# Split transport of v and gates, position 0 on GpSimd, and rows by ScalarE in a vision-transformer block

## The chip, the cores and the metric

One NeuronCore of a Trainium2 chip. The metric is the device time of one execution in microseconds, median over the runs. The core's engines are TensorE (PE), VectorE (DVE), ScalarE (ACT), GpSimd (POOL) and SyncE (SP), the last of which here only issues DMAs.

## The reference, cut to what matters

64 images of 3 x 96 x 96 are cut into 36 patches each; with D = 192 channels, three layers follow (all in float32):

```python
z0  = concat([cls, patches @ proj_w.T + proj_b], axis=1) + pos_embedding     # 64 x 37 x 192
u   = layernorm(z0)
z   = (u @ W_lin.T + b_lin).T                        # 576 channels: two gates, one v
z   = causal_conv3(z) + conv_b                       # taps at positions l, l-1, l-2
v   = z[v part] + u.T
h   = h_param * (exp(alphas * t) + win_b);  h = h / sum(abs(h), channels' order axis)
for i in range(2):
    v = v + softmax(z[gate i], over channels) * (long_conv(h[i], v) + v * Bmat[i])
x   = z0 + v.T + v.T @ W_out.T + b_out
out = x + tree_ffn(layernorm(x))                     # 21 nodes, one path of a tree for each token
```

Position 0 of every image holds the class token, the same in all images, so its projection is computed once. It reaches positions 1 and 2 of every image through the two older taps of the short convolution; in the kernel's counting, where patches start at 0, those are columns 0 and 1.

## The kernel before, in words

The 2304 patches lie in 19 tiles of 126 rows (plus row 0 for the class token). Tiles 0 to 15 form four steps of 4, tiles 16 to 18 the fifth (`STEPS`, step number g, `LAST` = 4, `DVE_SCALES` = 16). Pairs of tiles hold 7 images.

**First stage (to about 117 us).** For each tile TensorE embeds (L1020), VectorE normalises (L763), TensorE transposes (L1033) and projects the step in five chunks of channels (`in_project`, L1054; chunk c of step g). ScalarE takes a chunk out of PSUM with the youngest tap (`last_tap`, L626). VectorE's `first_taps` adds the middle tap (L777), then `kz`, the class token's share for columns 0 and 1 (L781, shown as L737, where the helper stands), then the oldest tap (L782). TensorE turns gates (`turn_gates`, L1068) and v (`turn_v`, L1077) back to rows; VectorE takes maxima (L787) and adds u to v (`v_tokens`, L793 and L737); ScalarE takes exponentials (L645) with their sums; VectorE inverts the sums (L799), and GpSimd scales the gates (`softmax_scale`, L574), for tiles 16 to 18 VectorE (L863). The last step takes its chunks in the order 3, 4, 0, 1, 2 (v first).

**Transport.** Rows must move to partitions (group of channels, position). That goes through DRAM: a tile's rows are written and read back in another order into `VG`, by SP in program order. Pairs 0 to 4 travel as `token_rows` (v and both gates, 2304 bytes a row, read in pieces of 768 bytes): SP writes pair p when GpSimd and VectorE are done with it, and then reads pair p-1 (L392). From `SPLIT` = 10 on, tiles travel in two parts, `v_rows` (256-byte pieces on the read) and `gate_rows` (512-byte pieces). Gates of tiles 12 to 15 are written and read by GpSimd's queue (L380, L392). Reads are three DMAs each, one for each group of channels. A staging slot is free again once its write has landed (`slot_free`, L347).

**Second stage (116 to 151 us).** After a warm-up product (L1004), TensorE mixes positions with a Toeplitz matrix (L1145), 16 blocks of 8 channels, 8 for each order; it waits for all v and pair reads. VectorE multiplies each block with its gate and adds it to v (L910, L912, shown as L737), and waits for all gates first. TensorE then runs a warm-up of two products and turns the result (`v_turn`, L1163) behind VectorE's last addition.

**Third stage (from 151 us).** Projection of pairs (L1175, L1176), residuals and moments on VectorE, the tree's path for lots of tiles (`walk`), turn of coefficients (`c_turn`, L1186), the copies by ScalarE (`c_evac`, L701), and `tree_out` (L1201) for each pair. A pair in `ACT_ROWS` gets its residual by an identity product on TensorE (L1200) and a copy by ScalarE (`row_evac`, L712); a pair in `DVE_ROWS` by an addition on VectorE (`rows_out`). SP writes pairs 0 to 9 to the output in order (L534).

## Time and profile before

| | before |
|---|---|
| median of 3 runs | 192.64 us (192.63 to 194.04) |
| profiled execution | 193.84 us |
| its span, first to last instruction | 191.7 us |
| mean granted TensorE clock | 0.971 |
| busy PE / PEld / DVE / ACT / POOL | 169.4 / 135.9 / 126.5 / 79.4 / 49.2 us |
| DMA | 26.88 MB, 140 GB/s mean |
| chain that ended last | PE 43%, DVE 25%, ACT 13%, DMA 9%, issue 5% |

Times in the rows are microseconds from the start of the span, mean durations nanoseconds. A row of a timeline gives start, duration, engine, line, operation, what it writes and reads, the count of merged instructions, and in brackets the idle time before it with what ended it. PEld is TensorE's weight load; SPq and POOLq are DMA issues. A float32 product is two passes, so two MATMUL rows.

### The profile page before, as it was taken

The page shows a single profiled execution, that of the slowest core. Times are in us where ns is not written, and L with a number is a line of the kernel's source. Part 1 is how long each engine was busy: PE and PEld are TensorE (multiplying, and loading weights), DVE is VectorE, ACT ScalarE, POOL GpSimd, SP SyncE. Part 2 cuts the span into 40 slices and gives each one's busy share as a digit, 9 for nine tenths or more (in the row PEclk, how much of TensorE's full clock was granted, in tenths as well). Part 3 has the DMA queues.
Part 4 walks back from the last instruction along what each step waited for, and adds up shares of the span by engine and source line. Part 5 has one row for each costly group of instructions (what it writes and reads, how often), then busy time and mean ns, then how long its engine had stood idle before and what let it go on. Part 6 is the DMA issues. An engine that isn't in the chain of part 4 may idle for free.

```text
span 191.7 us, 2899 instructions
## 1 busy us (share of the span) xinstructions
PE 169.4 (88%) x924; PEld 135.9 (71%) x924; DVE 126.5 (66%) x380; ACT 79.4 (41%) x221; POOL 49.2 (26%) x76
## 2 busy tenths in 40 slices
PE   7799969999999999998787479999999789969880
PEld 2699836675877577734466367999999478859780
DVE  4274523766688768879998956307999625666940
ACT  2100021248964696464762831000000289997320
POOL 7502020002003371356353670400000003435100
PEclk9999988999999999999999975999999999999999
DMA  6999589987750425627858999870000000000076
GB/s 213 362 391 404 183 180 189 152 189 193 198 198 8 111 92 150 129 69 179 201 129 220 238 231 286 189 122 1 0 3 0 0 2 0 3 0 0 7 179 208
DMA packets 19622, 26.88 MB, mean 140 GB/s; under 512 B 5370, under 2 KB 14562, under 8 KB 19275
## 3 DMA queue, kind: packets, MB, share of 16 engines
q1 hardware_dynamic: 18808, 24.59, 47.3%
q0 software_dynamic: 656, 1.73, 3.5%
q10 hardware_dynamic: 144, 0.39, 0.8%
q8 instruction: 7, 0.11, 0.3%
q14 instruction: 7, 0.06, 0.1%
HBM read 19.39 MB, written 7.31 MB: 139 GB/s over the span
## 4 chain that ended last, share of the span: by engine, by line
PE 43%; DVE 25%; ACT 13%; DMA 9%; issue 5%; SPq 1%; POOL 1%; DVEq 0%; ACTq 0%; POOLq 0%
PE bank L1020 17%; PE bank L1054 13%; DVE zc L737 6%; ACT zc L687 5%; DMA VG<-gate_rows 4%; DMA xbuf<-in_xT 3%; DVE toep_sb L737 3%; DVE zc L777 3%; DVE VG L737 3%; PE bank L1201 3%; DVE nmax L787 2%; DMA gate_rows<-xbuf 2%; DVE zc L782 2%; PE bank L1175 2%; PE bank L1068 1%
## 5 line engine op out<-in xcount | busy, mean ns | idle before, releaser
L1145 PEld LDWEIGHTS bank<-VG,toep_sb 111*111 111x111 f32 x256 | 32.2, 184 | 2.3 <-issue 1.5
L1145 PE MATMUL bank<-VG,toep_sb 111*111 111x128 f32 (+1 forms) x256 | 33.2, 295 | 0.0
L687 ACT COPY zc<-bank 64x144 f32<-64x144 f32 (+1 forms) x54 | 14.1, 262 | 37.4 <-PE bank L1163 36.1
L574 POOL TENSOR_SCALAR stage<-stage,rsum 127x192 f32<-127x192 f32 x24 | 18.0, 764 | 35.0 <-DVE rsum L799 35.0
L1054 PE MATMUL bank<-uTA,wlinA_sb 128*128 128x504 f32 (+5 forms) x50 | 24.7, 577 | 1.2 <-ACT uTB L611 0.7
L626 ACT ACTIVATE zc<-bank,convw_sb 128x504 f32<-128x504 f32 (+5 forms) x25 | 18.1, 733 | 16.6 <-PE bank L1054 16.6
L1054 PE MATMUL bank<-uTB,wlinB_sb 128*128 128x504 f32 (+5 forms) x50 | 24.1, 565 | 0.0
L777 DVE SCALAR_TENSOR_TENSOR zc<-bank,convw_sb,zc 128x490 f32<-128x490 f32 (+3 forms) x25 | 16.9, 677 | 7.5 <-ACT zc L626 7.5
L1020 PEld LDWEIGHTS bank<-wproj_sb,VG 128*127 128x127 f32 x120 | 19.7, 190 | 2.5 <-issue 2.5
L1020 PE MATMUL bank<-wproj_sb,VG 128*127 128x192 f32 x120 | 21.0, 327 | 0.4 <-DVE h L737 0.4
L1020 PE MATMUL bank<-wproj_sb,xbuf 128*127 128x192 f32 x108 | 20.0, 338 | 1.2 <-DMA xbuf<-in_xT 1.2
L1020 PEld LDWEIGHTS bank<-wproj_sb,xbuf 128*127 128x127 f32 x108 | 18.4, 197 | 3.2 <-issue 1.7
L645 ACT ACTIVATE stage<-bank,nmax 127x192 f32<-127x192 f32 x28 | 11.4, 416 | 14.1 <-DVE nmax L787 14.1
L1054 PEld LDWEIGHTS bank<-uTB,wlinB_sb 128*128 128x128 f32 (+1 forms) x50 | 9.4, 188 | 10.8 <-issue 10.2
L737 DVE TENSOR_TENSOR h<-bank,h 127x384 f32<-127x384 f32 (+1 forms) x16 | 8.3, 530 | 13.1 <-PE bank L1176 10.4
L737 DVE TENSOR_TENSOR zc<-bank,VG 111x512 f32<-111x512 f32 x16 | 10.9, 684 | 8.9 <-DMA VG<-gate_rows 8.9
L782 DVE SCALAR_TENSOR_TENSOR zc<-bank,convw_sb,zc 128x476 f32<-128x476 f32 (+3 forms) x25 | 16.6, 662 | 0.0
L595 POOL TENSOR_SCALAR vareps<-mv 127x2 f32<-127x2 f32 (+1 forms) x10 | 2.4, 237 | 47.5 <-ACT u L707 38.1
L1175 PE MATMUL bank<-woutA_sb,zc 128*127 128x214 f32 x38 | 10.7, 363 | 4.0 <-ACT zc L687 3.9
L1068 PE MATMUL bank<-ident_sb,zc 128*127 128x128 f32 x57 | 9.5, 285 | 5.1 <-ACT stage L645 2.4
L1068 PEld LDWEIGHTS bank<-ident_sb,zc 128*127 128x127 f32 x57 | 8.1, 192 | 7.5 <-issue 4.2
L610 ACT COPY uTA<-bank 128x253 f32<-128x253 f32 (+2 forms) x10 | 3.6, 356 | 19.9 <-PE bank L1037 19.9
(111 smaller groups left out, 273.4 us busy)
## 6 DMA issues: line engine op xcount, KB each, us to landing
VG<-in_xT SPq DMA_DIRECT2D x10, 381.0 KB, 9.5
xbuf<-in_xT SPq DMA_DIRECT2D x8, 381.0 KB, 16.6
token_rows<-stage SPq DMA_DIRECT2D x5, 567.0 KB
VG<-token_rows SPq DMA_DIRECT2D x15, 189.0 KB
toep_sb<-filter_rows SPq DMA_DIRECT2D x3, 660.8 KB
out_rows<-h SPq DMA_DIRECT2D x9, 189.0 KB
toep_sb<-filter_rows SPq DMA_DIRECT2D x3, 327.8 KB
strip_sb<-filter_rows SPq DMA_DIRECT2D x3, 327.8 KB
```

Source lines behind the costliest of these rows:

```text
L574: ins = nc.gpsimd.tensor_scalar(s, s, rsum[:, t, i:i + 1], None, ALU.mult)
L626: nc.scalar.activation(zc[0:m, g % 2, ch, cols], z_bank(n)[0:m, cols], ACT.Identity, bias=convw_sb[0:m, ch, 3:4], scale=convw_sb[0:m, ch, ...
L645: nc.scalar.activation(gates(t)[:, :, i, :], xs_bank(t)[0:ROWS, i * D:(i + 1) * D].rearrange("p (g d) -> p g d", g=GROUPS), ACT.Exp, bias= ...
L687: nc.scalar.copy(to, src[:, g, :, 1:]).then_inc(vT_copied, 1)
L737: return nc.vector.tensor_tensor(o, a, b, op)
L777: nc.vector.scalar_tensor_tensor(dst[:, :, 1:], src[:, :, 0:PATCHES - 1], convw_sb[0:m, ch, 1:2], dst[:, :, 1:], ALU.mult, ALU.add).then_i ...
L782: nc.vector.scalar_tensor_tensor(dst[:, :, 2:], src[:, :, 0:PATCHES - 2], convw_sb[0:m, ch, 0:1], dst[:, :, 2:], ALU.mult, ALU.add).then_i ...
L1020: ins = mm(tok_bank(t)[0:ROWS, 0:D], images(t)[:, c * ROWS:(c + 1) * ROWS], wproj_sb[:, c, :], start=(c == 0), stop=(c == KCH - 1))
L1054: ins = mm(z_bank(n)[0:m, cols], w[0:rows, c0:c0 + m], src[0:rows, g % 2, cols], start=a, stop=not a)
L1068: ins = nc.tensor.transpose(xs_bank(t)[0:ROWS, c * 128:(c + 1) * 128], zc[:, g % 2, c, rows_of(t)], ident_sb[:, :])
L1145: ins = mm(y_block(n)[:, :, j:j + wide], toep[i][:, d, :], V3[:, :, d:d + wide], start=True, stop=True)
L1175: mm(dst, vTA[s % 2][:, cols], woutA_sb[:, :], start=True, stop=False)
```

## The change

- `SPLIT` goes from 10 to 8: pair 4 (tiles 8 and 9) no longer travels in `token_rows`. From tile 8 on, v and gates travel apart. v of tiles 8 to 11 is one write and one read of 14 images, gates of tiles 8, 9 and of 10, 11 are two writes and one read.
- For pairs 0 to 3 SP reads pair p right after its own write, so it waits there until that write has landed.
- Tiles 16 and 17 find their slots free by the v write of tiles 8 to 11 and the gates' write of tiles 8 and 9.
- The addition for columns 0 and 1 leaves `first_taps` and becomes `position_0` on GpSimd, 25 of them (28 elements a partition, in the last step 16), in one order with the scalings: in chunk c of step g first this addition, then the scalings of step g-1 that belong to it. TensorE's turns wait for it by a new semaphore.
- `ACT_ROWS` gets pairs 0 and 2 too, `DVE_ROWS` loses them: two more identity products for each on TensorE, two more copies by ScalarE ahead of its third copy of coefficients.

```diff
--- before.py
+++ after.py
@@ -53,7 +53,7 @@
 USLOTS = 3 * BATCH
 STEPS = [list(range(t, min(t + BATCH, TILES))) for t in range(0, TILES, BATCH)]
 WIDE = 1 + BATCH * HALF_ROWS
-SPLIT = 3 * BATCH - 2
+SPLIT = 2 * BATCH
 GSEQ = GROUPS * SEQ
 PITCH = 2 * SEQ
 
@@ -240,9 +240,10 @@
         zero_written = sem("zero_written")
         pairs_in = sem("pairs_in")
         v_written = [sem(f"v_written{k}") for k in range(3)]
-        g_written = [sem(f"g_written{k}") for k in range(3)]
+        g_written = [sem(f"g_written{k}") for k in range(4)]
         v_in, g_in = sem("v_in"), sem("g_in")
         pool_in = sem("pool_in")
+        kz_added = sem("kz_added")
         kz_ready = sem("kz_ready")
         env_exp = sem("env_exp")
         filt_step = sem("filt_step")
@@ -348,8 +349,11 @@
             if t // BATCH == LAST - 1 or t == TILES - 1:
 
                 queue.wait_ge(tok_ready, TILES)
+            elif t >= DVE_SCALES:
+                queue.wait_ge(v_written[2], 16)
+                queue.wait_ge(g_written[3], 16)
             elif t >= BATCH:
-                p = (t - BATCH * (1 if t < 3 * BATCH else 2)) // 2
+                p = (t - BATCH) // 2
                 queue.wait_ge(written[p], 16)
                 if p == 0:
                     queue.wait_ge(zero_written, 16)
@@ -422,8 +426,8 @@
         TURNED = {7: [0, 1]}
         ROWS_AT = {8: [0, 1], 9: [2, 3]}
 
-        ACT_ROWS = [1, 3, 5, 7]
-        DVE_ROWS = [0, 2, 4, 6, 8, 9]
+        ACT_ROWS = [0, 1, 2, 3, 5, 7]
+        DVE_ROWS = [4, 6, 8, 9]
 
         def rows_done(queue, p):
             if p in ACT_ROWS:
@@ -499,30 +503,31 @@
                 write_pair(sp, p)
                 if p == 0:
                     write_zero(sp)
-                else:
-                    read_pair(sp, p - 1)
+                read_pair(sp, p)
                 if p == 1:
                     read_zero(sp)
 
             split, image = SPLIT // 2 * PAIR_IMAGES, DVE_SCALES // 2 * PAIR_IMAGES
-            sp.wait_ge(vtok_ready, SPLIT + 2)
-            to_memory(sp, v_rows, SPLIT, 2, 0, v_written[2])
-            read_pair(sp, SPLIT // 2 - 1)
+            sp.wait_ge(gate_ready, SPLIT + 2)
+            to_memory(sp, gate_rows, SPLIT, 2, D, g_written[3])
+            sp.wait_ge(vtok_ready, SPLIT + BATCH)
+            to_memory(sp, v_rows, SPLIT, BATCH, 0, v_written[2])
+            sp.wait_ge(v_written[2], 16)
+            from_memory(sp, v_rows, split, 2 * PAIR_IMAGES, 0, v_in)
             sp.wait_ge(vtok_ready, DVE_SCALES)
-            to_memory(sp, v_rows, SPLIT + 2, BATCH, 0, v_written[0])
-            sp.wait_ge(v_written[2], 16)
-            from_memory(sp, v_rows, split, PAIR_IMAGES, 0, v_in)
+            to_memory(sp, v_rows, SPLIT + BATCH, BATCH, 0, v_written[0])
             sp.wait_ge(vtok_ready, TILES)
             to_memory(sp, v_rows, DVE_SCALES, 2, 0, v_written[1])
             to_memory(sp, v_rows, TILES - 1, 1, 0, v_written[1])
-            sp.wait_ge(gate_ready, SPLIT + 2)
-            to_memory(sp, gate_rows, SPLIT, 2, D, g_written[2])
+            sp.wait_ge(gate_ready, SPLIT + BATCH)
+            to_memory(sp, gate_rows, SPLIT + 2, 2, D, g_written[2])
             sp.wait_ge(v_written[0], 16)
             from_memory(sp, v_rows, image - 2 * PAIR_IMAGES, 2 * PAIR_IMAGES, 0, v_in)
             sp.wait_ge(v_written[1], 16 * 2)
             from_memory(sp, v_rows, image, IMAGES - image, 0, v_in)
+            sp.wait_ge(g_written[3], 16)
             sp.wait_ge(g_written[2], 16)
-            from_memory(sp, gate_rows, split, PAIR_IMAGES, 1, g_in)
+            from_memory(sp, gate_rows, split, 2 * PAIR_IMAGES, 1, g_in)
             sp.wait_ge(gate_last, TILES - DVE_SCALES)
             to_memory(sp, gate_rows, DVE_SCALES, 2, D, g_written[1])
             to_memory(sp, gate_rows, TILES - 1, 1, D, g_written[1])
@@ -574,17 +579,28 @@
                     ins = nc.gpsimd.tensor_scalar(s, s, rsum[:, t, i:i + 1], None, ALU.mult)
                 ins.then_inc(gate_ready, 1)
 
+            def position_0(g, c):
+
+                n = len(ZCH) * g + c
+                ch, (cols, imgs) = order(g, c), columns(g)
+                m = ZCH[ch][1]
+                pool.wait_ge(tap1_ready, n + 1)
+                pool.wait_ge(kz_ready, min(n + 1, len(ZCH)))
+                dst = zc[0:m, g % 2, ch, 1:cols.stop].rearrange("p (b l) -> p b l", l=PATCHES)[:, :, 0:2]
+                nc.gpsimd.tensor_tensor(dst, dst, kz[0:m, ch, :].unsqueeze(1).broadcast_to([m, imgs, 2]),
+                                        ALU.add).then_inc(kz_added, 1)
+
             for g in range(len(STEPS)):
-                if STEPS[g][0] < DVE_SCALES:
-                    for t in STEPS[g]:
-
-                        if g + 3 < len(STEPS) and t == STEPS[g][len(STEPS[g + 3]) - 1]:
-                            rsqrt(g + 3, mv_ready, ve_ready, rstd_ready)
+                for c in range(len(ZCH)):
+                    position_0(g, c)
+                    for t in back(g - 1, c - 1):
+                        if g + 2 < len(STEPS) and t == STEPS[g - 1][len(STEPS[g + 2]) - 1]:
+                            rsqrt(g + 2, mv_ready, ve_ready, rstd_ready)
                         softmax_scale(t)
             pool.wait_ge(gate_ready, DVE_SCALES)
-            to_memory(pool, gate_rows, SPLIT + 2, BATCH, D, g_written[0])
+            to_memory(pool, gate_rows, SPLIT + BATCH, BATCH, D, g_written[0])
             pool.wait_ge(g_written[0], 16)
-            from_memory(pool, gate_rows, (SPLIT + 2) // 2 * PAIR_IMAGES, 2 * PAIR_IMAGES, 1, pool_in)
+            from_memory(pool, gate_rows, (SPLIT + BATCH) // 2 * PAIR_IMAGES, 2 * PAIR_IMAGES, 1, pool_in)
             for p, ts in enumerate(PAIRS):
                 pool.wait_ge(mv2_ready, p + 1)
                 if len(ts) == 2:
@@ -722,8 +738,8 @@
                 for k, part in WALKS.get(p - 1, []):
                     if part == 1:
                         gelu(k)
-            row_evac(1)
-            row_evac(3)
+            for p in range(4):
+                row_evac(p)
             c_evac(2)
             gelu(2)
             c_evac(3)
@@ -777,8 +793,6 @@
                 nc.vector.scalar_tensor_tensor(dst[:, :, 1:], src[:, :, 0:PATCHES - 1], convw_sb[0:m, ch, 1:2],
                                                dst[:, :, 1:], ALU.mult, ALU.add).then_inc(tap1_ready, 1)
                 dve.wait_ge(tap1_ready, n + 1)
-                dve.wait_ge(kz_ready, min(n + 1, len(ZCH)))
-                tt(dst[:, :, 0:2], dst[:, :, 0:2], kz[0:m, ch, :].unsqueeze(1).broadcast_to([m, imgs, 2]), ALU.add)
                 nc.vector.scalar_tensor_tensor(dst[:, :, 2:], src[:, :, 0:PATCHES - 2], convw_sb[0:m, ch, 0:1],
                                                dst[:, :, 2:], ALU.mult, ALU.add).then_inc(zc_ready, 1)
 
@@ -986,12 +1000,9 @@
                 residual(p)
                 for k, part in WALKS.get(p, []):
                     walk(k, part)
-            walk(2, 0)
-            walk(2, 1)
-            rows_out(0)
-            walk(2, 2)
-            walk(2, 3)
-            for p in DVE_ROWS[1:]:
+            for part in range(4):
+                walk(2, part)
+            for p in DVE_ROWS:
                 rows_out(p)
 
         @block.tensor
@@ -1061,6 +1072,7 @@
                 g = t // BATCH
 
                 pe.wait_ge(zc_ready, len(ZCH) * (g + 1))
+                pe.wait_ge(kz_added, len(ZCH) * (g + 1))
                 if t >= 2:
 
                     pe.wait_ge(exp_ready, 2 * (t - 1))
@@ -1072,6 +1084,7 @@
             def turn_v(t):
                 g = t // BATCH
                 pe.wait_ge(zc_ready, len(ZCH) * g + (2 if g == LAST else len(ZCH)))
+                pe.wait_ge(kz_added, len(ZCH) * g + (2 if g == LAST else len(ZCH)))
                 if t >= 2:
                     pe.wait_ge(vtok_ready, t - 1)
                 nc.tensor.transpose(v_bank(t)[0:ROWS, 0:128], zc[:, g % 2, 3, rows_of(t)], ident_sb[:, :])
```

## Rows read from the trace of the kernel before

**Rows 1.** The page, 40 slices of 4.8 us: PE and DMA busy tenths.

```profile
PE   7799969999999999998787479999999789969880
...
DMA  6999589987750425627858999870000000000076
```

**Rows 2.** Timeline of DVE, then of PE, 76 to 104 us.

```profile
88.00 0.39 DVE L737 TENSOR_TENSOR zc<-zc,kz 128x28 f32<-128x28 f32 x1
...
92.57 0.19 DVE L737 TENSOR_TENSOR zc<-zc,kz 128x28 f32<-128x28 f32 x1
92.67 0.71 DVE L782 SCALAR_TENSOR_TENSOR zc<-bank,convw_sb,zc 128x476 f32<-128x476 f32 x1
...
102.57 0.35 PE L1077 MATMUL bank<-ident_sb,zc 128*127 128x128 f32 x1 [0.90 <-DVE xbuf L737]
```

**Rows 3.** POOL: groups by line and form, then its timeline.

```profile
L558 POOL TENSOR_TENSOR rstd<-vareps,neghalf 127x4 f32<-127x4 f32 x4 | 4.2, 1044 | 0.3
...
L555 POOL TENSOR_SCALAR vareps<-mv 127x4 f32<-127x4 f32 x4 | 0.9, 230 | 35.2 <-DVE mv L753 35.2
...
99.43 2.98 POOL L574 TENSOR_SCALAR stage<-stage,rsum 127x192 f32<-127x192 f32 x4 [1.65 <-DVE rsum L799]
106.30 3.10 POOL L574 TENSOR_SCALAR xbuf<-xbuf,rsum 127x192 f32<-127x192 f32 x4 [3.89 <-DVE rsum L799]
```

**Rows 4.** Chain of waits in order of time: start, us, what.

```profile
109.95 0.60 PE bank L1068 x3
...
117.03 0.62 DVE xbuf L863 x2
...
118.02 3.90 DMA gate_rows<-xbuf
...
122.73 7.35 DMA VG<-gate_rows
...
130.29 0.70 DVE zc L737
```

**Rows 5.** Timeline of SP's DMA issues, 60 to 131 us.

```profile
98.21 1.97 SPq L392 DMA_DIRECT2D VG<-token_rows  x3
...
110.19 3.36 SPq L392 DMA_DIRECT2D VG<-v_rows  x6
```

**Rows 6.** Windows (last: PEclk, DMA share, GB/s), then packets 113:114 and 115.5:116.

```profile
116.00:118.00 2.00, 2.00 (x8) 1.59 (x8) 1.09 (x5) 0.80 (x4) 0.00 (x0) 0.50 0.89 312
...
124.00:126.00 2.00, 2.00 (x18) 1.95 (x17) 0.00 (x0) 0.00 (x0) 0.00 (x0) 1.00 1.04 184
...
DMA packets 704, 0.18 MB, mean 175 GB/s; under 512 B 704, under 2 KB 704, under 8 KB 704
...
DMA packets 183, 0.14 MB, mean 286 GB/s; under 512 B 28, under 2 KB 168, under 8 KB 183
```

**Rows 7.** Timeline of PEld at 116 us, of PE at 149 to 152.

```profile
116.41 1.72 PEld L1145 LDWEIGHTS bank<-VG,toep_sb 111*111 111x111 f32 x8 [1.48 <-issue]
...
149.44 1.90 PE L1004 MATMUL bank<-wproj_sb 128*128 128x512 f32 x4
151.68 0.89 PE L1163 MATMUL bank<-ident_sb,toep_sb 111*128 111x111 f32 x7 [0.34 <-DVE toep_sb L737]
```

**Rows 8.** Timeline of PE, 166 to 180 us.

```profile
177.81 0.49 PE L1200 MATMUL bank<-h,ident_sb 127*127 127x192 f32 x2
...
179.63 0.61 PE L1186 MATMUL bank<-ident_sb,toep_sb 127*21 127x127 f32 x4 [0.36 <-DVE toep_sb L978]
```

**Rows 9.** Timeline of DVE and SP at the end, then a window there.

```profile
186.11 0.82 DVE L737 TENSOR_TENSOR h<-bank,h 127x384 f32<-127x384 f32 x2 [1.40 <-PE bank L1201]
...
181.21 0.34 SPq L534 DMA_DIRECT2D out_rows<-h  x1
...
187.50 1.21 SPq L534 DMA_DIRECT2D out_rows<-h  x2
...
190.00:191.00 1.00, 0.00 (x0) 0.00 (x0) 0.00 (x0) 0.00 (x0) 0.00 (x0) 0.95 0.42 140
```

## The prediction, made before the changed kernel was run

> **What bounds the kernel now.** I read the page's forty slices first: TensorE is full up to about 85 us, and the DMA engines nearly so from 100 to 129 us and again at the very end [rows 1]. Up to 80 us TensorE's own work is the length (the chain of waits shows little else there), so nothing taken from VectorE there shortens anything. Then the chain in order of time: from 87 us it runs through VectorE, which has hardly a gap, and from 109.95 us through three equal rounds, one for each of tiles 16, 17, 18 (turn, maxima, exponentials, reciprocal, scaling), the last of which ends at 117.65. The write of the last gates follows (landed 3.90 us after issue), then their read (7.35 us), and at 130.29 VectorE begins sixteen mixing blocks [rows 4]. From 151.68 us the output stage runs on TensorE, ScalarE and VectorE, and the output queue ends it, nearly 5 us behind the last arithmetic [rows 7, 9]. So three places count: the lead into the last gates (87 to 117 us), the mixing (116 to 151), the tail.
>
> **Position 0 off VectorE.** The add holds VectorE for 0.10 us (92.57 to 92.67); one of the 25, at 88.00, is 0.39 long in place of 0.19 and holds it for some 0.3 [rows 2]. In steps 0 to 2 (15 of the 25) that is hidden under TensorE. Step 3 gives 0.3 + 4 x 0.10 = 0.7 us, so VectorE is 0.7 us ahead at 99 us; five more in step 4 could bring 1.2.
>
> **The same on GpSimd.** No row shows a plain two-input add there. From below it is bounded by the smallest arithmetic, 0.23 us for four elements; from above by the power of four elements, 1.04 us, which has two inputs as well but is dearer per element [rows 3]. Four scalings of 192 elements take 2.98 us, 0.745 each, so an element costs (0.745 - 0.23)/188 = 2.7 ns; with twice that for two inputs, the 16 elements of step 4 make 0.23 + 0.09 = 0.32. I take c = 0.30 us, by the small row, which it is nearest to. A price by itself: the Trainium skill, GPSIMD Engine Reference, section 3.1, measures 4497 ns for such an add over 2048 elements, 2.2 ns each; by it c would be an estimated 0.27 and the sum 0.1 us better. No run here shows that price.
>
> What matters is the queue. GpSimd scales tiles 10 and 11 from 99.43 to 102.41 [rows 3]. In the new order the first two adds of step 4 stand behind them, and TensorE's turns of v for tiles 16 to 18 wait for these adds (behind those turns: VectorE's v additions, the maxima of tile 12, all the rest of step 4). With VectorE 0.7 us ahead the scaling runs from 98.7 to 101.7, the two adds end at 101.7 + 2c = 102.3; before, the turn of tile 16 began at 102.57 [rows 2]. Gain there 0.3 us, not 0.9. Next, scaling 12 starts 0.3 before 106.30 [rows 3], at 106.0; plus 1.5, plus c, plus 1.5 for tile 13, plus c is 109.6, when the turn of tile 16's gates may start; it started at 109.95 [rows 4]. So the lead gains 0.35 to 0.4 us; with another c it changes by four times the difference: 0.65 at c = 0.23, a loss of 2.6 at c = 1.04. The three rounds behind keep their 7.7 us, and the last gates are written at 117.3.
>
> **The travel.** Before, pair 3 was read behind the write of pair 4, at 98.21, pair 4 later still, and v of tiles 12 to 18 from 110.19 on [rows 5]. After, pair 3 is read behind its own write, some 94 to 97 us, where the engines had room [rows 1]. v of tiles 8 to 11 is written at 97.5 and read at 102, v of 12 to 18 is read at about 106.5 to 109, then the gates of 8 to 11, then the last ones. The bytes are the same; one set of 768-byte pieces becomes 256 + 512. At full engines 704 pieces under 512 B passed from 113 to 114 us, 175 GB/s; the 512-byte reads of 124 to 126 us moved at 184 GB/s [rows 6]. Time goes by bytes, so I add nothing for the split. The Trainium skill, DMA: Bandwidth & Descriptors, Specifications, wants at least 512 B a piece for the full rate. If a piece of 256 cost as much as one of 512, the 756 added would take an estimated 1 us more; the row speaks against it, and it would raise the chance of the third rival below by a little.
>
> SP's pauses: each read waits some 3.5 us for its write to land. Behind the read of pair 2 stands the write of pair 3 (90.2); that wait, from 84.5 to 88, and 2 us of issue end just before. Costed at nothing; if it slips, up to 1 us of the slack below goes. VectorE's v addition for tile 16 now waits for the v write of tiles 8 to 11. Two writes of 378 KB from 97.2 and 97.5, 0.8 us to the first bytes, 2.5 us at 300 GB/s, 1 us to the signal: landed at 101.8. The addition would start at 102.8, so 1 us covers it.
>
> At 118 us there remain GpSimd's read (756 KB), the last write and the last read (432 KB each): 1.6 MB at some 215 GB/s, 7.5 us. Gates are in by about 127; the bound is 130.1 - 0.4 = 129.7, if nothing of the backlog goes.
>
> **What is late next.** VectorE's sixteen blocks take from 130.29 to 151.64, 1.334 us each. TensorE has nearly no room: its first block starts at 116.41, its last passes end at 149.44, the warm-up follows (1.90), and the next real work starts at 151.68 after 0.34 us of waiting for VectorE [rows 7]. With gates before 129, TensorE bounds this stage, and the gain is its own shift plus 0.34. The shift is 0.4 from the lead and 0.2 from v: the last 28 small pieces pass from 115.5 to 116 [rows 6], and at 116.41 the weight load ends 1.48 us of idleness [rows 7]. v will be in near 112, so the warm-up alone holds TensorE there. That may be half a microsecond earlier, but at a granted clock of 0.50 (1.2 GHz) [rows 6], so I count 0.2. Middle: 0.4 + 0.2 + 0.34 = 0.95 us. If gates come no earlier than 129.7: 0.4.
>
> **The tail.** Pairs 0 and 2 by ScalarE cost TensorE two identity products each, 0.33 us for the two passes of one (177.81 to 178.14) [rows 8]: 1.3 us. They stand ahead of the turn of coefficients at 179.63, which waited 0.36 us for VectorE. VectorE's coefficients come 0.65 later too, since pair 9's projection stands behind pair 0's products. So the turn is 1.3 - 0.36 = 0.94 us late, and everything behind it: the last rows, ready at 186.11 + 0.82 = 186.93, will be ready at 187.87. ScalarE's two copies lie in its idle time. VectorE's two additions fewer take nothing off this path. But the first outputs start at about 177.1 instead of 181.21, so the first four pairs (0.76 MB) are out of the queue. The last output, ready at 186.93, was the second of the two issues between 187.50 and 188.71, begun about 188.1; data ended near 190.5, the span at 191.7 [rows 9]. After: ready 187.9, issued at once, 0.4 of issue, 0.8 to the first bytes, 0.35 of data, 1.1 to the end: 190.55, a gain of 1.1 us. Bounds: with the old 4.77 us from ready row to end, a loss of 0.94; with 2.3 us, a gain of 1.5.
>
> Sum, against the profiled span of 191.7 us (that execution took 193.84, 2.1 outside the span, and is 1.2 above the median of 192.64): 0.95 + 1.1 = 2.05 us less, a span of 189.65, and 190.6 on the median.
>
> **Rivals.**
> - **The output queue doesn't set the end.** TensorE's 0.94 us then comes in full and eats the middle's 0.95: 192.6. For it: each identity product stands on the chain. Against: a row ready at 186.93 and issued 1.2 us later.
> - **GpSimd becomes the bound of step 4**, at the adds behind the scalings of 10/11 and of 13. Even c = 0.30 takes back 0.8 of the 1.2 us. At c = 0.81 the whole gain is gone (2.05 = 4 x 0.51), at 1.04 the time is 193.6, and from 1.3 on it is slower by over 1%. For it: the power's 1.04 us; against: the plain 0.23.
> - **The backlog stays**, because seven more images of gates stand ahead of the last ones: gates in at 129.7, middle 0.4, time 191.1.
> - **GpSimd is no bound**: c of 0.23 or less, or it starts the scalings earlier; lead 0.7 to 1.2, time 190.3 to 189.8.
>
> **How the numbers follow.** About 1%, 1.9 us, is what a measurement of this kernel can tell from no change. Chances: forecast 0.47; output queue not the end 0.17; GpSimd the bound (c over 0.5) 0.10; backlog 0.11; GpSimd no bound 0.15. The forecast's own range, 190.1 to 191.2, lies across the 1% line of 190.7, somewhat over half of it below: 0.29, plus 0.15, plus 0.02 where two terms are better at once, 0.46 for faster. Slower by over 1% needs c of 1.3, or 0.8 together with the first rival: 0.06. Same: 0.48. The range of 189.4 to 192.7 takes in the first, third and fourth rival and leaves out a dear GpSimd add.
>
> **What would show it.** The adds as GpSimd rows of 0.25 to 0.35 us; the turn of tile 16's gates near 109.6; v complete near 112; last gates in before 129, and VectorE waiting for TensorE in the last blocks; the output stage from 150.7; the first output before 178, and less than 3 us from the last ready row to the end. Wrong would be adds over 0.5 us, gates after 129, or 4 us and more behind the last row.

## The result: slower by 1.5%, and the profile after

The changed kernel takes 1.0151 times as long as the one before, with a 95% interval of 1.0092 to 1.0211. The medians of four executions each are 196.22 us after and 193.34 us before, those of the three of each that the ratio counts 195.81 and 192.64, where the prediction had 190.6 against 192.64. A second set of runs of the same changed kernel gave 1.0113 (1.003 to 1.0195). Executions over 1.5% longer than the fastest of their kernel are left out of every ratio here, and the profiles of four variants (position 0 alone, all but the travel, the pairs one behind, the last read held back) are of such executions. The profiled execution took 195.81 us with a span of 194.0, against 193.84 and 191.7 before.

The page after, part 2, the span in forty slices of 4.85 us, to be held against [rows 1]:

```profile
PE   7799969999999999999769399997999489969992
...
PEclk9999999999999999999996957999999969999999
DMA  5999579987750665337558795970000000000444
```

The DMA line now falls to 0.5 between two full slices ("8795970", at 102 to 136 us) where [rows 1] shows the engines nearly full all the way. The chain that ended last, in order of time (start, duration, what):

```profile
109.02 0.61 PE bank L1080 x3
...
116.12 0.62 DVE xbuf L877 x2
116.75 0.31 SPq L384
117.11 3.68 DMA gate_rows<-xbuf
...
121.59 10.26 DMA VG<-gate_rows
132.07 0.70 DVE zc L753
```

The places are those of [rows 4]. The arithmetic ahead of the last gates ends at 116.74 in place of 117.65; their write lands 3.68 us after issue (3.90 before); but the read that the mixing waits for takes 10.26 us where it took 7.35. VectorE starts mixing at 132.07, not 130.29. SP's queue and GpSimd's, the transfers of this stretch (start, duration of issuing, what, idle before):

```profile
100.10 1.29 SPq L396 DMA_DIRECT2D VG<-v_rows  x3
101.43 0.46 SPq L384 DMA_DIRECT2D v_rows<-xbuf  x1
...
105.83 4.27 SPq L396 DMA_DIRECT2D VG<-v_rows  x6
110.21 2.06 SPq L396 DMA_DIRECT2D VG<-gate_rows  x3
116.75 0.31 SPq L384 DMA_DIRECT2D gate_rows<-stage  x1
117.11 0.41 SPq L384 DMA_DIRECT2D gate_rows<-xbuf  x1
120.80 1.21 SPq L396 DMA_DIRECT2D VG<-gate_rows  x3
```
```profile
97.35 2.98 POOL L579 TENSOR_SCALAR stage<-stage,rsum 127x192 f32<-127x192 f32 x4 [0.67 <-DVE rsum L813]
100.30 0.38 POOL L590 TENSOR_TENSOR zc<-zc,kz 128x16 f32<-128x16 f32 x2
...
112.48 0.94 POOL L384 DMA_DIRECT2D gate_rows<-xbuf  x1 [0.30 <-POOL xbuf L579]
119.81 2.25 POOL L396 DMA_DIRECT2D VG<-gate_rows  x3 [6.40 <-DMA gate_rows<-xbuf]
```

GpSimd issues its write of 756 KB at 112.48, behind the 756 KB of gates for tiles 8 to 11 that SP has just asked for, and can issue its read of the same bytes only 7.33 us later; before, the two were 6.16 apart. SP's last read follows 0.99 us behind GpSimd's read, where it was 2.38. The page's windows of that stretch (window, length, PEclk, DMA share, GB/s) show that the engines are not simply full:

```profile
108.00:110.00 2.00, 1.00 0.60 143
110.00:112.00 2.00, 1.00 0.90 148
...
118.00:120.00 2.00, 0.78 0.74 279
120.00:122.00 2.00, 1.00 0.30 36
122.00:124.00 2.00, 1.00 0.99 156
124.00:126.00 2.00, 1.00 1.21 159
126.00:128.00 2.00, 1.00 1.01 105
```

Between 120 and 122 us they stand nearly idle, since both reads had waited for their writes; after that they are busy at 105 to 159 GB/s, where [rows 6] has 184.

TensorE (same columns as the queues):

```profile
100.78 0.35 PE L1090 MATMUL bank<-ident_sb,zc 128*127 128x128 f32 x1 [1.20 <-POOL zc L590]
...
102.31 1.24 PE L1065 MATMUL bank<-uTA,wlinA_sb 128*128 128x288 f32 x2
103.35 1.17 PE L1065 MATMUL bank<-uTB,wlinB_sb 128*128 128x288 f32 x2
...
133.64 16.13 PE L1158 MATMUL bank<-VG,toep_sb 111*111 111x128 f32 x128 [0.98 <-DVE VG L753]
149.59 1.90 PE L1015 MATMUL bank<-wproj_sb 128*128 128x512 f32 x4
153.46 0.88 PE L1176 MATMUL bank<-ident_sb,toep_sb 111*128 111x111 f32 x7 [1.97 <-DVE toep_sb L753]
156.08 0.79 PE L1188 MATMUL bank<-woutA_sb,zc 128*127 128x214 f32 x2 [1.74 <-ACT zc L703]
```

It waits 1.20 us for GpSimd's adds, then 0.98 and 1.97 us for VectorE's mixing blocks; before, the waits in these places were 0.90 us for VectorE [rows 2] and, ahead of the output stage, 0.34 [rows 7]. Behind the first and behind the last of these waits the granted clock falls to the 1.2 GHz level (window, length, PE busy, PEclk, DMA share, GB/s):

```profile
102.00:104.00 2.00, 2.00 (x6) 0.50 0.94 233
...
156.00:158.00 2.00, 1.92 (x6) 0.60 0.01 4
158.00:160.00 2.00, 2.00 (x9) 0.54 0.00 0
```

**Where the 2.3 us of span went**, from the two profiles. The stretch up to 78 us is 1.46 us shorter after, which I take for no effect of the change: the profiled execution of before had a granted clock of 0.52 at 27 to 29 us and this one had full clock. That explains it in part only, as the kernel before with SP's read (below) had full clock there too and is 0.35 us ahead at this point. From there to the write of the last gates the lead is 0.55 us longer (-0.91 in place of the -1.46 that it starts with); the low clock at 102 us lies in this stretch. From that write's issue to the first mixing block: 130.29 - 117.66 = 12.63 before, 132.07 - 116.75 = 15.32 after, +2.69. VectorE's sixteen blocks: as before. From the output stage's start to the last ready row: 186.93 - 151.68 = 35.25 before, 191.05 - 153.46 = 37.59 after (the row's end is 190.23 + 0.82), +2.34. From there to the end of the span 4.77 before, 2.95 after, -1.82. The sum is -1.46 + 0.55 + 2.69 + 2.34 - 1.82 = +2.3.

### The profile page after: what moved, and what is told of

Same layout as the page of the kernel before. It is cut to its first block, busy times and chain, and to the rows that moved or that the text cites. A ratio compares the mean times of both kernels' runs of the same rounds, so it can differ in the third digit from the quotient of the medians.

```text
span 194.0 us, 2914 instructions
## 1 busy us (share of the span) xinstructions
PE 172.2 (89%) x932; PEld 139.5 (72%) x932; DVE 123.3 (64%) x353; ACT 80.5 (41%) x223; POOL 54.6 (28%) x101
## 3 DMA queue, kind: packets, MB, share of 16 engines
q0 software_dynamic: 656, 1.73, 4.0%
## 4 chain that ended last, share of the span: by engine, by line
PE 49%; DVE 19%; ACT 11%; DMA 11%; issue 4%; POOL 2%; SPq 1%; DVEq 0%; ACTq 0%; POOLq 0%
PE bank L1031 17%; PE bank L1065 16%; ACT zc L703 5%; DMA VG<-gate_rows 5%; DVE zc L753 5%; DMA xbuf<-in_xT 3%; PE bank L1214 3%; DVE toep_sb L753 3%; DVE VG L753 3%; PE bank L1080 3%; PE bank L1213 2%; DMA gate_rows<-xbuf 2%; PE bank L1188 2%; ACT stage L661 2%; PE bank L1189 2%
## 5 line engine op out<-in xcount | busy, mean ns | idle before, releaser
L1158 PEld LDWEIGHTS bank<-VG,toep_sb 111*111 111x111 f32 x256 | 32.9, 187 | 3.0 <-issue 2.2
L1158 PE MATMUL bank<-VG,toep_sb 111*111 111x128 f32 (+1 forms) x256 | 33.8, 298 | 1.0 <-DVE VG L753 1.0
L1065 PE MATMUL bank<-uTA,wlinA_sb 128*128 128x504 f32 (+5 forms) x50 | 24.4, 571 | 1.0 <-ACT uTB L627 0.7
L1065 PE MATMUL bank<-uTB,wlinB_sb 128*128 128x504 f32 (+5 forms) x50 | 23.9, 560 | 0.0
L753 DVE TENSOR_TENSOR zc<-bank,VG 111x512 f32<-111x512 f32 x16 | 10.9, 684 | 11.6 <-DMA VG<-gate_rows 11.6
L753 DVE TENSOR_TENSOR h<-bank,h 127x384 f32<-127x384 f32 (+1 forms) x14 | 7.3, 527 | 15.7 <-PE bank L1189 12.6
L1065 PEld LDWEIGHTS bank<-uTB,wlinB_sb 128*128 128x128 f32 (+1 forms) x50 | 9.4, 188 | 10.4 <-issue 9.6
L661 ACT ACTIVATE stage<-bank,nmax 127x192 f32<-127x192 f32 x28 | 11.4, 417 | 12.9 <-DVE nmax L801 12.9
L1188 PE MATMUL bank<-woutA_sb,zc 128*127 128x214 f32 x38 | 11.4, 383 | 3.9 <-ACT zc L703 3.8
L590 POOL TENSOR_TENSOR zc<-zc,kz 128x28 f32<-128x28 f32 (+3 forms) x25 | 5.5, 232 | 26.6 <-DVE zc L793 26.6
```

What stands on the lines that cost most here:

```text
L661: nc.scalar.activation(gates(t)[:, :, i, :], xs_bank(t)[0:ROWS, i * D:(i + 1) * D].rearrange("p (g d) -> p g d", g=GROUPS), ACT.Exp, bias= ...
L753: return nc.vector.tensor_tensor(o, a, b, op)
L1065: ins = mm(z_bank(n)[0:m, cols], w[0:rows, c0:c0 + m], src[0:rows, g % 2, cols], start=a, stop=not a)
L1158: ins = mm(y_block(n)[:, :, j:j + wide], toep[i][:, d, :], V3[:, :, d:d + wide], start=True, stop=True)
L1188: mm(dst, vTA[s % 2][:, cols], woutA_sb[:, :], start=True, stop=False)
```

## The experiments

The first theory was that the travel costs, at the last gates' read; the rivals were GpSimd's adds and the rows given to ScalarE. The changes of one kernel against the other are given as the lines that differ.

**The same kernel again.** 

> The changed kernel once more, to have its time beside its parts on the same chip. Its first profile showed the last gates' read landing 10.3 us after issue (7.35 before), a stage of mixing that VectorE started at 132.07, and a granted clock near 0.6 when the output stage began. Theory TRAVEL (the read of the last gates lands late because of how the transfers now meet): the read takes over 9 us again and the time is 1.5 to 3 us above before. Theory ROWS (TensorE's added identity products set the loss): the last row is ready about 1 us later counted from the start of the output stage, the time 1 us above before whatever the read does. Theory CLOCK (no part of it costs, a clock level in one stretch of TensorE decides run by run): times spread over 3 us and overlap those of before.

1.0113 (1.003 to 1.0195). Its profile has the same long gate transport: GpSimd's read 8.10 us behind its write, SP's last read 0.99 behind that, mixing 11.98 behind GpSimd's read. That pattern is not one execution's, and neither is the low clock at the start of the output stage (0.50 from 156 to 158 us). The low clock at 102 us does not come back: behind the same wait of 1.20 us the clock stays at 1.00 here, and GpSimd's write comes earlier.

```profile
102.20 0.69 PE L1065 MATMUL bank<-uTA,wlinA_sb 128*128 128x288 f32 x2
111.64 0.94 POOL L384 DMA_DIRECT2D gate_rows<-xbuf  x1 [0.30 <-POOL xbuf L579]
```

**The rows alone** (on the kernel before).

```diff
-        ACT_ROWS = [1, 3, 5, 7]
-        DVE_ROWS = [0, 2, 4, 6, 8, 9]
+        ACT_ROWS = [0, 1, 2, 3, 5, 7]
+        DVE_ROWS = [4, 6, 8, 9]
```

> The kernel before with only the rows of pairs 0 and 2 moved to ScalarE. Theory ROWS: 1 us slower than before, or more (1.3 us of products on TensorE's path less 0.36 us of idle time there). Prediction's view: 1.1 us faster, since the first output leaves near 177 instead of 181 us and the last row goes out at once, 3 us or less ahead of the end. Theory TRAVEL: within 0.5 us of before.

0.9937 (0.9876 to 0.9998). The output stage starts at 151.63 and the span ends at 190.6: 39.0 us, against 40.0 before. The last row is ready 36.05 us behind the start of the stage (35.25 before), the first output is issued at 177.04, and 2.9 us lie between last row and end. This part gains its microsecond.

**Position 0 alone** (on the kernel before; the VectorE add goes, GpSimd's `position_0` and TensorE's waits for it come).

> The kernel before with only the addition for columns 0 and 1 moved to GpSimd. Prediction's view with the measured 0.22 us for an addition: the lead into the last gates is 0.5 to 0.7 us shorter, the middle stage 0.7 us earlier, time 0.7 us faster. Rival: while VectorE waits for TensorE behind GpSimd's two scalings at 98 to 101 us, TensorE idles and its granted clock falls to 0.5 for the next products; then the lead gains nothing and the time is within 0.5 us of before.

0.9974 (0.9909 to 1.0039): no difference that can be told, and the interval is too wide to see 0.4 us in it.

**The travel alone** (SPLIT of 8, each pair read behind its own write, the new writes and reads).

> The kernel before with only the transport changed (v and gates apart from tile 8 on, pairs read behind their own write). Theory TRAVEL: slower by 1.5 to 2.5 us, the last gates' read lands 9 us or more behind its issue and VectorE starts mixing 1 us or more later than at 130.3. Prediction's view: v is in by 112, the last gates by 127 to 129, time 0.3 to 0.6 us faster. Theory ROWS: no slower than before.

1.0255 (1.0175 to 1.0336). The product of the three parts is 0.9937 x 0.9974 x 1.0255 = 1.016, and the whole is 1.0151: the travel is the whole loss, and the rest gives a part of it back. It is about twice the 1.5 to 2.5 us expected: besides the longer transport (mixing starts at 132.75), this profile has the low clock at the start of the output stage too, whose last row is ready 36.91 us behind its start, 35.25 before.

**All but the travel.** 

> The changed kernel with its transport undone: position 0 on GpSimd and the rows on ScalarE stay. Theory TRAVEL (the loss is in the transport alone, 2.5% by the run with that part alone): 0.5 to 1.2% faster than before, the last gates' read lands 7 to 9 us after issue, mixing starts near 130.5. Rival (the parts act on each other, position 0 and the clock eat the gain): within 0.3% of before.

0.9942 (0.9861 to 1.0023), which fits the same sum from the other side.

**Each pair behind its own write, with the old split.**

```diff
-                else:
-                    read_pair(sp, p - 1)
+                read_pair(sp, p)
...
-            read_pair(sp, SPLIT // 2 - 1)
```

> The kernel before with one piece of the transport alone: each of pairs 0 to 4 is read right behind its own write; the split stays at tile 10. Theory LATE GATES (the loss comes from the gates of tiles 8 and 9 that now stand in the queue ahead of the last ones): this one is within 0.5% of before or faster, mixing starts at 130.3 or earlier. Rival PAUSE (SP waits for its own writes and everything behind comes later): 1% or more slower, v of tiles 12 on is written later than at 103.8.

1.0259 (1.0161 to 1.0358), by another road than the changed kernel. Gates are in time (VectorE's mixing starts at 129.01), but v is not. TensorE's first mixing product:

```profile
113.94 2.08 PE L1002 MATMUL bank<-wproj_sb 128*128 128x512 f32 x2
119.84 34.34 PE L1143 MATMUL bank<-VG,toep_sb 111*111 111x128 f32 x256 [3.83 <-issue]
154.00 1.90 PE L1002 MATMUL bank<-wproj_sb 128*128 128x512 f32 x4
```

and where SP's queue stood for a pair's write (engine and line, waited for: sum, times, longest):

```profile
SPq L392 <- DMA token_rows<-stage: 18.9, 5, 4.5
```

Five pauses of 3.8 us on average, in a queue that has all of v behind it, put v 3.4 us late: 119.84 against 116.41 in [rows 7]. In the changed kernel the same waits sum to 13.1 us over four pairs and v is in by 112; the kernel before has one, of 1.4 us. So with pair 4 on the late side of the split the pauses leave v in time, and with the split at 10 they don't.

**The pairs one behind again, with the new split.**

```diff
-                read_pair(sp, p)
+                else:
+                    read_pair(sp, p - 1)
...
+            read_pair(sp, SPLIT // 2 - 1)
```

> The changed kernel with pairs 0 to 3 read one pair behind again, pair 3 behind the write of v of tiles 8 to 11, so only the split, position 0 and the rows differ from before. Theory LATE GATES: the reading of the pairs plays no part at this split; GpSimd's write still lands 7 us or more after issue and the time stays at 1.0 to 1.5% above before. Rival PAUSE (reading behind the own write costs by itself, 2.6% at the split of tile 10): 1% or more below the changed kernel. Prediction's view: the same or 1 us slower, since pair 3's 0.57 MB are then back between 98 and 102 us.

1.001 (0.9935 to 1.0084), but from three executions, and its profile looks like that of the changed kernel (write to read 8.48, SP's last read 0.97 behind that, mixing at 132.19, the same 1.97 us wait of TensorE behind the warm-up). By the time alone the rival has it: the interval lies below that of the changed kernel (1.0092 to 1.0211), by the 1% and more that reading behind the own write was to cost. By the profile it has not: it gives no place where a gain could come from, but its execution took 195.69 us, and the three that the ratio counts 191.87 to 194.30. The two don't agree, and whether SP's pauses cost something at this split stays open. That they are not the main loss is shown by the early gates on the travel alone, below, which keep the pauses.

**The gates of tiles 8 and 9 read earlier**, behind the v read of tiles 8 to 11.

```diff
             from_memory(sp, v_rows, split, 2 * PAIR_IMAGES, 0, v_in)
+            sp.wait_ge(g_written[3], 16)
+            from_memory(sp, gate_rows, split, PAIR_IMAGES, 1, g_in)
...
-            from_memory(sp, gate_rows, split, 2 * PAIR_IMAGES, 1, g_in)
+            from_memory(sp, gate_rows, split + PAIR_IMAGES, PAIR_IMAGES, 1, g_in)
```

> The changed kernel, but the gates of tiles 8 and 9 (7 images) are read right behind the v read of tiles 8 to 11, near 102 us, where the engines are 0.3 busy, and not with those of 10 and 11 near 110. Theory LATE GATES: GpSimd's write lands 1 us or more earlier than in the changed kernel (6.3 us or less after its issue, there 7.3 to 8.1), the last read lands earlier by 1 us or more, time 1 to 2 us below the changed kernel. Rival OVERLAP (the last read is slow because it runs at once with GpSimd's read, both issued within 1 us; before, 2.4 us apart): the read still takes over 9 us and the time stays within 0.5 us of the changed kernel.

0.9897 (0.9815 to 0.9979): one read of seven images moved turns a loss of 1.5% into a gain of 1%, more than the 1 to 2 us expected. Half as many images now stand ahead of GpSimd's write, which is landed and read back 6.64 us after its issue in place of 7.33 (6.3 or less was expected); SP's last read comes 1.74 behind; mixing starts at 128.84, 10.76 behind GpSimd's read instead of 12.26:

```profile
111.44 0.94 POOL L384 DMA_DIRECT2D gate_rows<-xbuf  x1 [0.30 <-POOL xbuf L580]
118.08 2.25 POOL L396 DMA_DIRECT2D VG<-gate_rows  x3 [5.70 <-DMA gate_rows<-xbuf]
```

The two spans differ by 4.8 us (194.0 and 189.2), and the transport is less than half of it: GpSimd's write is issued 1.0 us earlier (this one has no low clock at 102 us), from there to the mixing it takes 2.2 us less, and the output stage up to the last row takes 36.05 us in place of 37.59, since its clock doesn't fall.

**A longer warm-up ahead of the output stage** (`warm_up(2, rewarm, ...)` becomes `warm_up(4, rewarm, ...)`), against the low clock at 156 us.

> The changed kernel with four warm-up products in place of two between mixing and output stage. In its profiles TensorE idled 1.97 us there and its granted clock then was 0.5 to 0.6 for about 4 us. Theory CLOCK: with the gap filled by 1.7 us of products the clock stays at 1.0 as before, the output stage's first projections take 0.36 us a pair of passes instead of 0.71 to 0.79, and the time falls by 1 to 1.5 us. Rival: the granted clock falls all the same, or the longer warm-up delays the turns; time within 0.3 us of the changed kernel.

1.014 (1.0041 to 1.0239), no better. TensorE's wait ahead of 152.24 shrinks to 0.26 us (from 1.97), and the granted clock is still 0.50 from 156 to 158 us. The second wait, 1.74 us for ScalarE at 154.86, is there in every profile, 1.73 or 1.74 us long, with a drop behind it or without. Of the other profiles, those with a wait for VectorE of 1.86 to 1.97 us ahead of the stage (the changed kernel twice, the travel alone, position 0 alone, all but the travel, the pairs one behind) show the drop, and those with 0.97 or less (before, and nine variants) don't. This one, with 0.26, shows it all the same. So the wait goes with the drop in all profiles but the one in which I filled it, and what decides stays open.

**The last read held back.** Two things differed at the read: it followed GpSimd's by 0.99 us, and GpSimd's write was late. Here SP's last read waits for the first third of GpSimd's.

```diff
             sp.wait_ge(g_written[1], 16 * 2)
+            sp.wait_ge(pool_first, 16)
             from_memory(sp, gate_rows, image, IMAGES - image, 1, g_in)
```

> The changed kernel; SP issues the read of the last gates only when the first third of GpSimd's read (tiles 12 to 15) has landed. Over eight profiles so far the two issues lie 0.9 to 4.7 us apart, and the time from GpSimd's read to the first mixing block on VectorE is 11.9 to 12.3 us where they are 1.0 us apart, 10.1 to 10.8 where 1.7 or more. Theory OVERLAP (running at once slows both): with the two 2.5 us or more apart, that time is 11 us or less, mixing starts about 1 us earlier than in the changed kernel, time 0.5 to 1 us lower. Rival (the gap only moves with the earlier writes, the work is the same): the later issue comes out as a later landing, 12 us or more, time equal or 0.5 to 1 us higher.

0.9962 (0.9898 to 1.0027). SP's read is now issued 4.57 us behind GpSimd's, and mixing starts 9.81 behind GpSimd's read instead of 12.26: asking later brings all of it in sooner. From GpSimd's write to the mixing it is 17.43 us, 19.59 in the changed kernel.

**All last gates on one queue**: GpSimd still writes, but SP issues the read.

```diff
+            sp.wait_ge(g_written[0], 16)
+            from_memory(sp, gate_rows, (SPLIT + BATCH) // 2 * PAIR_IMAGES, 2 * PAIR_IMAGES, 1, pool_in)
...
-            pool.wait_ge(g_written[0], 16)
-            from_memory(pool, gate_rows, (SPLIT + BATCH) // 2 * PAIR_IMAGES, 2 * PAIR_IMAGES, 1, pool_in)
```

> The changed kernel, with the read of the gates of tiles 12 to 15 issued by SP ahead of its last read, and not by GpSimd. Theory OVERLAP in the form TWO QUEUES (GpSimd's and SP's queue disturb each other): all gates are in 10.5 us or less after GpSimd's write has landed, 1.5 us earlier than in the changed kernel. Rival (it is the number of 512-byte pieces, whoever issues them): 11.5 to 12.5 us again, time within 0.5 us of the changed kernel.

0.9954 (0.9907 to 1.0001). The same bytes, with both reads back to back:

```profile
117.97 3.78 SPq L396 DMA_DIRECT2D VG<-gate_rows  x6
```
```profile
127.03 0.69 DVE L753 TENSOR_TENSOR zc<-bank,VG 111x512 f32<-111x512 f32 x1 [7.52 <-DMA VG<-gate_rows]
```
```profile
120.00:122.00 2.00, 1.00 0.90 191
122.00:124.00 2.00, 1.00 0.90 185
124.00:126.00 2.00, 1.00 0.84 170
```

9.06 us from the first read to the mixing, at 170 to 191 GB/s with the engines at 0.84 to 0.90. In the changed kernel's windows above the share is 0.99 to 1.21 and the rate 105 to 159. So bytes, and pieces as asked for, do not make the read slow: both are equal here. The pieces that the profile records are not. Between 119 and 131 us of the changed kernel GpSimd's queue shows (packets, MB, share of the 16 engines)

```profile
q0 software_dynamic: 336, 0.78, 41.6%
```

that is 2.3 KB a piece for the read that was asked for in pieces of 512 bytes, where SP's queue in this run shows 745 pieces for 0.37 MB between 122 and 124 us. So this run changes the queue and the size of the recorded pieces together, and does not tell them apart.

**Do the reliefs add?** Two combinations: the early gates with the last read held back, and the early gates with SP's read.

> Both: gates of tiles 8 and 9 read early, and the last read held until the first third of GpSimd's has landed. Theory OVERLAP: mixing starts 0.3 to 0.5 us earlier than with the early read alone (128.84), time 0.2 to 0.5 us lower. Rival: the same or up to 1 us later; the stage behind is bounded by TensorE's products from 128.9 on in any case.

> The changed kernel with both reliefs in one: gates of tiles 8 and 9 read early, and the gates of 12 to 15 read by SP instead of GpSimd. Theory TWO CAUSES (late gates ahead of the write, and two queues at once behind it, are separate): GpSimd's write lands 6.6 us or less after issue, all gates are in 9.5 us after it, mixing starts by 127, v is not needed earlier; TensorE then bounds the stage, so the time is 1.0 to 1.5% below before, no more than 0.3% under the better single relief. Rival ONE CAUSE: SP's queue now holds everything, mixing starts at 128 or later and the time is no better than with the early read alone (0.9897).

0.9881 (0.9832 to 0.993) and 0.9937 (0.9888 to 0.9986). I had held the late landing and the close reads for two causes. From GpSimd's write to the mixing, the profiles of all the runs say (us):

| kernel | write to its read | SP's last read behind that | read to mixing | write to mixing |
|---|---|---|---|---|
| before | 6.16 | 2.38 | 10.74 | 16.90 |
| changed | 7.33 | 0.99 | 12.26 | 19.59 |
| changed, again | 8.10 | 0.99 | 11.98 | 20.08 |
| changed, longer warm-up | 7.98 | 0.99 | 11.90 | 19.88 |
| changed, pairs one behind | 8.48 | 0.97 | 11.41 | 19.89 |
| travel alone | 7.87 | 0.92 | 11.89 | 19.76 |
| position 0 alone | 7.16 | 1.24 | 11.50 | 18.66 |
| all but the travel | 6.31 | 1.35 | 11.10 | 17.41 |
| rows alone | 6.22 | 2.12 | 10.10 | 16.32 |
| own write, old split | 5.93 | 4.70 | 10.76 | 16.69 |
| early gates | 6.64 | 1.74 | 10.76 | 17.40 |
| last read held back | 7.62 | 4.57 | 9.81 | 17.43 |
| both | 6.57 | 5.03 | 10.89 | 17.46 |
| SP's read | 6.64 | one queue | 9.06 | 15.70 |
| SP's read, early gates | 6.16 | one queue | 9.55 | 15.71 |
| travel alone, early gates | 7.08 | 1.43 | 10.65 | 17.73 |
| before, SP's read | 5.93 | one queue | 9.19 | 15.12 |

Either relief gives 2.2 us, both together no more; SP's read gives 3.9, with the early gates no more. The same kernel twice differs by 0.5. The theory of two causes that add falls, and I read it as one chain: what stands ahead of GpSimd's write makes it land late, that brings its read close to SP's, and the meeting costs. Each relief breaks the chain at one link. The last link is shown by the read held back and the first by the early gates, but the first is no clean rule: the write was read back after 6.6 to 8.5 us with 14 images of gates asked for just ahead, after 5.9 to 7.2 in the other profiles. Position 0 alone has 18.66 with the transport untouched: its GpSimd write is issued at 112.29, 0.28 us behind SP's read of gates, where before it was issued at 113.39, 0.25 ahead of it. Its time shows no loss.

**The early gates on the travel alone.**

> The kernel before with the transport alone, but with the gates of tiles 8 and 9 read early. Without the early read this was 2.55% slower than before. Theory LATE GATES (those 7 images ahead of the last writes and reads are the loss): within 0.5% of before, mixing starts at 130.5 or earlier. Rival PAUSE (SP's waits behind its own writes cost as they did with the split at tile 10, 2.6%): still 1.5% or more slower.

1.0037 (0.9963 to 1.011), from 1.0255. The one read takes back the loss of the travel by itself, with SP's four pauses still there; the kernel with rows and position 0 as well has 0.9897.

**SP's read on the kernel before** (the same edit there).

> The kernel before with only the read of the gates of 12 to 15 issued by SP. Theory TWO QUEUES: all gates in 8.5 to 9.5 us behind the landing of GpSimd's write (10.7 before), mixing starts near 129, the time falls by 0.3 to 0.7 us, since TensorE's last products at 149.4 leave 0.34 us. Rival: with the issues 2.4 us apart the queues do not disturb each other; mixing starts at 130 or later, time within 0.2% of before.

1.0033 (0.9976 to 1.0089). Mixing starts at 128.20 instead of 130.29, and the 0.3 to 0.7 us expected don't show, though an interval of 0.6% either way would hide them. The profile is clearer: TensorE's mixing, 33.96 us from 116.16 on, ends no earlier (at 150.1, before at 149.6) and the output stage starts at 151.67, before at 151.68. So gates that come earlier bring nothing here, once they come before TensorE is through.

## Why the prediction was wrong, point by point

**The step that failed** is in "The travel", at "At 118 us there remain GpSimd's read (756 KB), the last write and the last read (432 KB each): 1.6 MB at some 215 GB/s, 7.5 us. Gates are in by about 127". They were in at 131.9. The step stood against its own rows, too: before, the same bytes were left at 118 us and were in at 130.1, which is 12 us and not 7.5. It failed twice. It took the rest for bytes at a rate, where it was an order: GpSimd's read could be issued only at 119.81, when its own write had landed, and from 120 to 122 us the engines moved 36 GB/s with nearly all of both reads still to come. And the rate, once the reads ran, was 105 to 159 GB/s for the two queues' reads 0.99 us apart. The step also called 129.7 a bound "if nothing of the backlog goes", as though the changed order could only help. I had counted "seven more images of gates ahead of the last ones" as a rival, at the right place, but at 191.1 us, 0.5 above the forecast; the place cost 2.7 us of transport.

**"Time goes by bytes, so I add nothing for the split"** is not refuted. At first sight it is: this is the stretch of 108 to 112 us after the change, in which nearly all pieces are small,

```profile
DMA packets 2139, 0.58 MB, mean 145 GB/s; under 512 B 2037, under 2 KB 2139, under 8 KB 2139
```

where the same four microseconds moved 1.13 MB before, at 282 GB/s, with writes going along and 942 small pieces among them. With the old split and pairs read behind their own writes, 112 to 114 us look slower yet:

```profile
DMA packets 920, 0.25 MB, mean 126 GB/s; under 512 B 907, under 2 KB 918, under 8 KB 920
```

But the engines were not full in these stretches: their share was 0.32 from 108 to 109 us, while the read got going, and 0.39 from 113 to 114 in the other kernel, while it ran out. The microseconds in which they were busy look like [rows 6]. From 109 to 110 us after the change, at a share of 0.89:

```profile
DMA packets 794, 0.20 MB, mean 200 GB/s; under 512 B 794, under 2 KB 794, under 8 KB 794
```

The next one has 567 pieces and 140 GB/s at 0.99, 112 to 113 us of the other kernel 647 and 178 GB/s at 0.84, and before the change 112 to 115 us have 788, 704 and 716 packets, 208, 175 and 181 GB/s. SP's 512-byte pieces moved at 170 to 191 GB/s with the engines at 0.84 to 0.90 (SP's read, above). So 256-byte pieces went at 140 to 208 GB/s, no clear step below the larger ones. The Trainium skill, DMA: Bandwidth & Descriptors, Specifications, wants at least 512 B a piece for the full rate; by these rows the loss from half of that is small or nothing. The small pieces were not what lost the time in any case: v was in by 112, and reads of the same bytes cost 9.06 or 12.26 us.

**What is late next** came out reversed. I had TensorE as the bound and VectorE waiting for it. TensorE waited 0.98 and 1.97 us for VectorE. The reading behind it, that TensorE bounds the stage when gates come early, is right: the kernel before with SP's read shows it.

**Position 0.** c was taken as 0.30 us; it measures 0.22. The forms of GpSimd's adds (busy, mean ns, idle before):

```profile
L590 POOL TENSOR_TENSOR zc<-zc,kz 128x28 f32<-128x28 f32 x16 | 3.6, 239 | 17.3 <-DVE zc L793 17.3
L590 POOL TENSOR_TENSOR zc<-zc,kz 128x16 f32<-128x16 f32 x4 | 0.9, 218 | 3.3 <-DVE zc L793 3.3
```

The 12 elements more cost 21 ns, 1.75 each. The queue was right: the two adds stand behind the scalings of tiles 10 and 11 and TensorE waits for them. In the first profile the lead lost 0.55 us where I had a gain of 0.35 to 0.4, since TensorE did not pick up at full speed behind that wait: the two L1065 groups at 102.31 take 1.24 and 1.17 us, at a granted clock of 0.50, where before they took 0.72 and 0.65. That is not the rule, though. Counted from the projection that starts at 78.15 us before, 76.69 after and 76.79 in the same kernel again, GpSimd's write comes after 35.24, 35.79 and 34.85 us. In the six profiles without the move it is 35.24 to 35.28; with it, all eleven have the wait of 1.20 us, seven keep the full clock behind it and have 34.85 to 34.87, a gain of 0.4, and four have the low clock and 35.44 to 35.79. So the forecast gain came in seven of eleven profiles, and what decides on the clock stays open. "GpSimd is no bound" was right on the price, 0.22, and wrong on what follows: the lead gained 0.4 and not 0.7 or more.

**The slack and v.** "Landed at 101.8" for the v write of tiles 8 to 11 was too late rather than too early: SP could issue its read at 100.10. VectorE waited for no transfer from 96 to 112 us, so the addition for tile 16 had its slot, and v was complete by 112: from 112 to 116 us only 86 pieces under 512 B pass, and TensorE's first mixing product starts at 114.96. Both as forecast.

**The tail.** The step held where it ran alone. With the rows alone the last row is 0.80 us later in the stage (0.94 forecast), the first output is issued at 177.04 (177.1), 2.9 us lie between last row and end (less than 3), and the span gains 1.1 us, as forecast. In the changed kernel the output stage's arithmetic grew by 2.34. The other 1.54 us is the stretch at 156 to 160 us at the low clock, in which pairs of passes follow each other every 0.72 us where it is 0.36 at full clock; with the early gates, whose clock stays full, the same arithmetic takes 36.05 us, as with the rows alone. The first output left at 180.41 and not before 178; the stage had begun 2.8 us later than forecast. No step had the low clock, and nothing in [rows 7] or [rows 8] would have given it.

In the sum, the middle was to gain 0.95 us and lost 1.78 by the start of the output stage (151.68 to 153.46), or 3.2 with the 1.46 that this execution was ahead at 78 us (0.55 of it lies in the lead, with the low clock at 102 us); the tail was to gain 1.1 and lost 2.34 - 1.82 = 0.5. The range of 189.4 to 192.7 was too low since the transport, the term that went wrong, was bounded on its far side at the time it took before.

## What to carry to other kernels

A chain of write, signal and read is priced by its order as well as by its bytes: look at what stands in the queues ahead of each write that is read back, since a microsecond there moves the read against whatever else is asked for then. Where a read of large consequence meets one of another queue, spread them or put both on one queue, and measure one link at a time, since reliefs of one chain don't add. A bound written "as before if nothing is gained" is no bound: moving bytes ahead of a transfer needs a price for the loss too. The lowest ratio has the changed kernel with the gates of tiles 8 and 9 read early and the last read held back, 0.9881 (0.9832 to 0.993); the early gates alone (0.9897), the early gates with SP's read (0.9937) and the rows alone (0.9937) lie below the kernel before too, with intervals that overlap.

## What the runs showed of the hardware that I had not expected

- Two gate reads of 512-byte pieces, 756 and 432 KB, took 11.4 to 12.3 us, up to VectorE's first mixing block, when GpSimd's queue and SP's asked within 1 us of each other, 10.7 to 11.5 at 1.2 to 1.4 us, 9.8 to 10.9 when they were 1.7 us or more apart, and 9.1 to 9.6 when both were on SP's queue. Why is open. The Trainium skill, DMA: Bandwidth & Descriptors, Queues, rings and completion order, says that an engine takes turns between the queues that have work, and, of the transfers issued by SP, that the completion signal lands only behind the engine's earlier writes, whatever their queue. Either would tie the two reads' ends to each other; the runs show the times and not whether it is one of them, nor what part the larger pieces play that GpSimd's queue records.
- A write of 756 KB on GpSimd's queue could be read back 5.9 to 8.5 us after issue. That more reads ahead make it later is what the early gates show (6.64 for 7.33 and 8.10; on the travel alone 7.08 for 7.87); how an engine divides itself between them no row says.
- The granted clock fell to 0.50 behind a wait of TensorE of 1.20 us in four profiles, and stayed at 1.00 behind the same wait in seven. In windows of 2 us it fell to 0.50 to 0.54 behind two waits, of 1.86 to 1.97 us and of 1.74 us, in all six profiles that have them, and behind 0.26 and 1.74 in the one where I filled the first. That stretch costs 1.5 us in the output stage (37.59 against 36.05), and filling the first wait changed nothing.
- An addition of two inputs on GpSimd, 128x28 in float32, takes 239 ns, and 128x16 takes 218: 1.75 ns an element and some 0.19 us that does not depend on their number.
